# Layer 0's products half a quad further ahead, its chunks spread over four tiles, and known MLP parts in the last quad

**Trace summary.** How to read it: one execution, slowest core, us unless ns; L and a number is a source line. 1 busy time by engine, 2 the same in 40 slices (tenths; PEclk the granted TensorE clock), 3 DMA queues, 4 the chain that set the end, 5 groups by cost and what they waited for, 6 DMA issues and landing times. The chain is left out here.

```text
span 742.3 us, 10090 instructions
## 1 busy us (share of the span) xinstructions
PE 677.3 (91%) x2631; PEld 484.4 (65%) x2631; DVE 471.2 (63%) x954; ACT 540.5 (73%) x1939; POOL 460.0 (62%) x445
## 2 busy tenths in 40 slices
PE   3248799999999999999999999999999999998998
PEld 3144577777777676777776767676767777774443
DVE  4114567777877777777777676777777777784000
ACT  2024679797979797979797979798888888894002
POOL 6721658687878777777878686868686646431000
PEclk9559899999999999999999999999999999997999
DMA  5405504040403030303131312122121213300000
GB/s 195 149 16 152 158 2 95 2 94 2 94 3 93 4 92 4 92 4 92 4 92 5 91 8 78 18 69 28 56 40 44 50 41 122 139 1 0 0 1 0
DMA packets 103772, 41.40 MB, mean 56 GB/s; under 512 B 86961, under 2 KB 90033, under 8 KB 103074
## 3 DMA queue, kind: packets, MB, share of 16 engines
q1 hardware_dynamic: 98594, 39.47, 20.8%
q0 software_dynamic: 5120, 1.29, 1.7%
HBM read 11.29 MB, written 2.59 MB: 19 GB/s over the span
## 5 line engine op out<-in xcount | busy, mean ns | idle before, releaser
L415 ACT ACTIVATE prod<-ps_y,xt 128x128 f32<-128x128 f32 x1792 | 496.6, 438 | 90.5 <-PE ps_y L659 82.1
L657 PE MATMUL ps_y<-w_hi,x_hi 128*128 128x512 f32 (+1 forms) x640 | 308.1, 481 | 16.0 <-issue 7.8
L659 PE MATMUL ps_y<-w_hi,x_lo 128*128 128x512 f32 (+1 forms) x640 | 249.4, 390 | 0.0
L658 PE MATMUL ps_y<-w_lo,x_hi 128*128 128x512 f32 (+1 forms) x640 | 249.1, 389 | 0.0
L323 POOL TENSOR_TENSOR prod<-prod 128x512 f32<-128x512 f32 x128 | 165.8, 1295 | 133.7 <-ACT prod L415 132.4
L529 DVE SCALAR_TENSOR_TENSOR prod<-ps_y,xt,prod 128x128 f32<-128x128 f32 x576 | 165.0, 344 | 63.9 <-PE ps_y L659 63.6
L298 POOL DMA_INDIRECT rows<-in_table,index x160 | 152.8, 955 | 42.7 <-issue 35.9
L657 PEld LDWEIGHTS ps_y<-w_hi,x_hi 128*128 128x128 f32 x640 | 120.8, 189 | 71.9 <-issue 35.9
L536 DVE TENSOR_REDUCE prod<-prod 128x128 f32<-128x1536 f32 x64 | 112.2, 1753 | 69.2 <-ACT prod L415 42.5
L658 PEld LDWEIGHTS ps_y<-w_lo,x_hi 128*128 128x128 f32 x640 | 120.9, 189 | 47.1 <-issue 25.5
L659 PEld LDWEIGHTS ps_y<-w_hi,x_lo 128*128 128x128 f32 x640 | 120.6, 188 | 25.3
(11 more groups left out here) (62 smaller groups left out, 252.4 us busy)
## 6 DMA issues: line engine op xcount, KB each, us to landing
room<-room SPq DMA_DIRECT2D x80, 234.0 KB
room<-room SPq DMA_DIRECT2D x48, 78.0 KB
emb_room<-rows SPq DMA_DIRECT2D x180, 5.0 KB
rows<-in_table,index POOLq DMA_INDIRECT x160
g_all<-in_L_rec_W SPq DMA_DIRECT2D x1, 2496.0 KB
room<-room SPq DMA_DIRECT2D x16, 156.0 KB
w2t_dram<-g_all SPq DMA_DIRECT2D x1, 2496.0 KB
room<-w2t_dram SPq DMA_DIRECT2D x1, 2496.0 KB, 8.9
```

Of the source, the lines that this page charges most:

```text
L415: ins = nc.scalar.activation(prod[:, SLOT[k] + m // 2, :, m % 2], ps_y[:, g % YBANKS, m * H:(m + 1) * H], ACT.Copy, scale=xt[:, q % 2, ti, ...
L657: nc.tensor.matmul(y, hi, w1_hi[:, cols], start=True, stop=False)
L658: nc.tensor.matmul(y, hi, w1_lo[:, cols], start=False, stop=False)
L659: nc.tensor.matmul(y, lo, w1_hi[:, cols], start=False, stop=True).then_inc(y_made, 1)
```

**Timings so far.**

| what | before |
|---|---|
| time, median of 3 runs | 744.68 us (744.41 to 748.7) |
| the profiled execution's own time | 744.08 us |
| its span | 742.3 us |
| TensorE (PE) busy | 677.3 us, 91% |
| ScalarE (ACT) busy | 540.5 us, 73% |
| VectorE (DVE) busy | 471.2 us, 63% |
| GpSimd (POOL) busy | 460.0 us, 62% |

**Task.**

```python
X0 = e                                  # 512 x 39 x 16, gathered from 39 tables
Xi = X0
for W, b in Ws:                         # three layers of 128 outputs
    Wr = W.reshape(H, F0, Fi)
    Xi = einsum('hjk,bjd,bkd->bhd', Wr, X0, Xi) + b
    res.append(Xi.sum(axis=2))
z = concatenate(res, axis=1)            # 512 x 384
h = concatenate([z, dense_ctx], axis=1) # 512 x 400
h = maximum(h @ W_top1 + b_top1, 0)     # 512
h = maximum(h @ W_top2 + b_top2, 0)     # 256
y = h @ W_top3
```

**Modification.** For quads after the first, the seven chunks of the next quad are summed behind groups 0, 4 and 8 of tile 0, groups 1 and 8 of tile 1, group 8 of tile 2 and group 2 of tile 3. The products of chunks 0 and 1 are made at the end of the quad before; rows are repeated in tile 1, turned and kept in tile 2. The windows get a semaphore apart from the shared rows. In the last quad four matmuls of the MLP that depend on known inputs alone go behind group 3 of each tile; the first layer's other known parts follow the last tile, into banks that are free earlier, and r3 is computed ahead of the part of g_all that waits on nothing new. The core of the diff:

```diff
-MULTIPLIED_IN = {(1, 0): range(0, 1), (1, 1): range(1, 4), (2, 0): range(4, 5), (2, 1): range(5, CHUNKS)}
-GATHERED_IN = {(0, 0): range(0, 1), (0, 1): range(1, 5), (3, 0): range(5, 6), (3, 1): range(6, GATHERS)}
-REPEATED_IN = (2, 1)
-SUMMED_AFTER = {(1, 8): 0, (2, 0): 1, (2, 2): 2, (2, 4): 3, (2, 6): 4, (2, 9): 5, (3, 1): 6}
+MULTIPLIED_IN = {(0, 0): range(2, 3), (0, 1): range(3, 4), (1, 0): range(4, 5), (1, 1): range(5, 6),
+                 (2, 0): range(6, CHUNKS)}
+MULTIPLIED_AHEAD = {(3, 1): range(0, 2)}
+GATHERED_IN = {(0, 1): range(0, 2), (1, 1): range(2, 4), (2, 1): range(4, 8), (3, 0): range(8, 9),
+               (3, 1): range(9, GATHERS)}
+REPEATED_IN = (1, 1)
+TURNED_AFTER, KEPT_AFTER = (2, 4), (2, 6)
...
+SUMMED_AFTER = {(0, 0): 0, (0, 4): 1, (0, 8): 2, (1, 1): 3, (1, 8): 4, (2, 8): 5, (3, 2): 6}
+FIRST_SUMMED_AFTER = {(1, 8): 0, (2, 0): 1, (2, 2): 2, (2, 5): 3, (2, 7): 4, (2, 9): 5, (3, 2): 6}
+MLP_AFTER = {(0, 3): (0, 0), (1, 3): (1, 0), (2, 3): (0, 1), (3, 3): (1, 1)}
...
+        ps_h1 = [ps_tr[:], ps_x1[:], ps_y[:, 0, :], ps_y[:, 1, :]]
+        ps_r3 = ps_y[:, 2, :]
+        ps_h2 = [ps_y[:, 3, :], ps_y[:, 4, :]]
+        ps_out = ps_g[0:1, :]
...
             def multiply(q, c):
                 if c == 0:
-                    wait(pool, shifted[q % 2], 16 * MOVES * ((q + 1) // 2))
+                    wait(pool, shared[q % 2], 16 * SPC * ((q + 1) // 2))
+                    wait(pool, z_used, CHUNKS * (q - 1) + 1)
+                if c == 1:
+                    wait(pool, cut[q % 2], 16 * (CHUNKS - 1) * ((q + 1) // 2))
...
-                    if g == 3 and ti == 3 and q + 1 < QUADS:
+                    if g == 4 and ti == 3 and q + 1 < QUADS:
                         keep_x1(q + 1)
...
+            def known_mlp1(m, part):
+                if (m, part) == (0, 0):
+                    pe.wait_ge(late_mlp, 64)
+                    pe.wait_ge(bd_made, QUADS)
+                    pe.wait_ge(x1_lo_made, QUADS)
+                    pe.wait_ge(r1_made, QUADS)
+                if (m, part) == (0, 1):
+                    pe.wait_ge(r1_done, 1)
+                w, z = (wt1[0:C, 3, m * P:(m + 1) * P], dense_t[:]) if part == 0 else (wt1[:, 0, m * P:(m + 1) * P], r1[:])
+                nc.tensor.matmul(ps_h1[m], w, z, start=part == 0, stop=False)
...
-            pe.wait_ge(act_step, ACT_STEPS * TILES)
-            pe.wait_ge(dve_step, DVE_STEPS * TILES)
-            mlp1(3, C, dense_t[:], True, False)
-            pe.wait_ge(r1_done, 1)
-            mlp1(0, P, r1[:], False, False)
+            for m in range(2, MC1):
+                if m == 2:
+                    pe.wait_ge(dve_step, DVE_STEPS * (TILES - 1) + DVE_DONE[YBANKS])
+                else:
+                    pe.wait_ge(act_step, ACT_STEPS * (TILES - 1) + ACT_GROUPS.index(YBANKS + 1) + 1)
+                for part in range(2):
+                    known_mlp1(m, part)
             sum_d(TILES - 1)
             pe.wait_ge(late_w2, 16)
             pe.wait_ge(g_kept, TILES)
-            mlp1(1, P, g_all[:, F, :], False, False)
+            pe.wait_ge(act_step, ACT_STEPS * TILES)
             for j in range(F):
-                ins = nc.tensor.matmul(ps_x1[:], w2t[:, j * H:(j + 1) * H], g_all[:, j, :],
-                                       start=j == 0, stop=j == F - 1)
+                ins = nc.tensor.matmul(ps_r3, w2t[:, j * H:(j + 1) * H], g_all[:, j, :], start=j == 0, stop=j == F - 1)
             ins.then_inc(r3_summed, 1)
+            for m in range(MC1):
+                nc.tensor.matmul(ps_h1[m], wt1[:, 1, m * P:(m + 1) * P], g_all[:, F, :], start=False, stop=False)
             pe.wait_ge(r3_made, 1)
```

More of the change, by code:

```diff
@@ L28 @@
 REP = SPC * F
-MOVES = SPC + CHUNKS - 1
 XROWS = REP + CHUNKS - 1
@@ L63 @@
 REDUCTIONS = 2
-MULTIPLIED_IN = {(1, 0): range(0, 1), (1, 1): range(1, 4), (2, 0): range(4, 5), (2, 1): range(5, CHUNKS)}
-GATHERED_IN = {(0, 0): range(0, 1), (0, 1): range(1, 5), (3, 0): range(5, 6), (3, 1): range(6, GATHERS)}
-REPEATED_IN = (2, 1)
-SUMMED_AFTER = {(1, 8): 0, (2, 0): 1, (2, 2): 2, (2, 4): 3, (2, 6): 4, (2, 9): 5, (3, 1): 6}
+MULTIPLIED_IN = {(0, 0): range(2, 3), (0, 1): range(3, 4), (1, 0): range(4, 5), (1, 1): range(5, 6),
[5 more added lines that the diff above has]
+TURNED_AFTER, KEPT_AFTER = (2, 4), (2, 6)
+FIRST_MULTIPLIED_IN = {(1, 0): range(0, 1), (1, 1): range(1, 4), (2, 0): range(4, 5), (2, 1): range(5, CHUNKS)}
+FIRST_REPEATED_IN = (2, 1)
+FIRST_TURNED_AFTER, FIRST_KEPT_AFTER = (3, 0), (3, 1)
+FIRST_GATHERED_IN = {(0, 0): range(0, 1), (0, 1): range(1, 5), (3, 0): range(5, 6), (3, 1): range(6, GATHERS)}
+SUMMED_AFTER = {(0, 0): 0, (0, 4): 1, (0, 8): 2, (1, 1): 3, (1, 8): 4, (2, 8): 5, (3, 2): 6}
+FIRST_SUMMED_AFTER = {(1, 8): 0, (2, 0): 1, (2, 2): 2, (2, 5): 3, (2, 7): 4, (2, 9): 5, (3, 2): 6}
 SUM_D_AFTER = 6
+MLP_AFTER = {(0, 3): (0, 0), (1, 3): (1, 0), (2, 3): (0, 1), (3, 3): (1, 1)}
 HALF = FIRST[GROUPS // 2] * H
@@ L197, in build @@
         emb_turned, x0_made = sem("emb_turned"), sem("x0_made")
-        shifted = [sem("shifted_0"), sem("shifted_1")]
+        shared = [sem("shared_0"), sem("shared_1")]
+        cut = [sem("cut_0"), sem("cut_1")]
         first_shared = sem("first_shared")
@@ L267, in _ @@
                 sp.wait_ge(x0_made, q + 1)
-                share_rows(q, shifted[q % 2])
+                share_rows(q, shared[q % 2])
                 for c in range(1, CHUNKS):
-                    cut_window(q, c, shifted[q % 2])
+                    cut_window(q, c, cut[q % 2])
                 if q + 1 < QUADS:
@@ L312, in multiply @@
                 if c == 0:
-                    wait(pool, shifted[q % 2], 16 * MOVES * ((q + 1) // 2))
+                    wait(pool, shared[q % 2], 16 * SPC * ((q + 1) // 2))
+                    wait(pool, z_used, CHUNKS * (q - 1) + 1)
+                if c == 1:
+                    wait(pool, cut[q % 2], 16 * (CHUNKS - 1) * ((q + 1) // 2))
                 r = chunk_rows(c)
                 window = bz[0:r, c, :] if c else x0[0:r, q % 2, :]
-                if c == 0:
-                    wait(pool, z_used, CHUNKS * (q - 1) + 1)
                 nc.gpsimd.tensor_tensor(bz[0:r, c, :], window, xa[0:r, :], ALU.mult).then_inc(z_made, 1)
@@ L341, in between @@
                 if q + 1 < QUADS:
-                    for c in MULTIPLIED_IN.get((ti, part), ()):
+                    for c in (MULTIPLIED_IN if q > 0 else FIRST_MULTIPLIED_IN).get((ti, part), ()):
                         multiply(q + 1, c)
-                if q + 2 < QUADS and (ti, part) == REPEATED_IN:
-                    repeat_rows(q + 2)
+                if q + 2 < QUADS:
+                    if (ti, part) == (REPEATED_IN if q > 0 else FIRST_REPEATED_IN):
+                        repeat_rows(q + 2)
+                    for c in MULTIPLIED_AHEAD.get((ti, part), ()):
+                        multiply(q + 2, c)
                 if q + 3 < QUADS:
@@ L348, in between @@
                         make_index(q + 3)
-                    for g in GATHERED_IN.get((ti, part), ()):
+                    for g in (GATHERED_IN if q > 0 else FIRST_GATHERED_IN).get((ti, part), ()):
                         gather(q + 3, g)
@@ L433, in _ @@
                         keep_xt(q + 1)
-                    if g == 3 and ti == 3 and q + 1 < QUADS:
+                    if g == 4 and ti == 3 and q + 1 < QUADS:
                         keep_x1(q + 1)
-                    if g == 6 and (T == 0 or ti == 3 and q + 2 < QUADS):
-                        keep_x0(1 if T == 0 else q + 2)
+                    if (T, g) == (0, 6):
+                        keep_x0(1)
+                    if q + 2 < QUADS and (ti, g) == (KEPT_AFTER if q > 0 else FIRST_KEPT_AFTER):
+                        keep_x0(q + 2)
                     if g == 7 and T > 0:
@@ L443, in _ @@
             act.wait_ge(r3_summed, 1)
-            nc.scalar.activation(r3, ps_x1[:], ACT.Identity, bias=b02_sum[:, 1:2]).then_inc(r3_made, 1)
+            nc.scalar.activation(r3, ps_r3, ACT.Identity, bias=b02_sum[:, 1:2]).then_inc(r3_made, 1)
             for m in range(MC1):
                 act.wait_ge(h1_summed, m + 1)
-                nc.scalar.activation(h1[:, m, :], ps_y[:, m, :], ACT.Relu, bias=bt1[:, m:m + 1]).then_inc(h1_made, 1)
+                nc.scalar.activation(h1[:, m, :], ps_h1[m], ACT.Relu, bias=bt1[:, m:m + 1]).then_inc(h1_made, 1)
             for m in range(MC2):
                 act.wait_ge(h2_summed, m + 1)
-                src = ps_y[:, YBANKS - 1, :] if m == 0 else ps_g[:]
-                nc.scalar.activation(h2[:, m, :], src, ACT.Relu, bias=bt2[:, m:m + 1]).then_inc(h2_made, 1)
+                nc.scalar.activation(h2[:, m, :], ps_h2[m], ACT.Relu, bias=bt2[:, m:m + 1]).then_inc(h2_made, 1)
             act.wait_ge(y_summed, 1)
-            nc.scalar.copy(y_row[0:1, :], ps_tr[0:1, :]).then_inc(y_out, 1)
+            nc.scalar.copy(y_row[0:1, :], ps_out).then_inc(y_out, 1)
         @block.vector
@@ L566, in _ @@
                     spread(q + 1)
```

(44 more changed lines are left out.)

**Outcome.** New time over old: 1.0464, so slower.

The changed kernel is slower: 780.21 us, median of ten runs (776.36 to 782.94), beside 745.15 us for the kernel before. The ratio is 1.0464, 95% interval 1.0435 to 1.0493. The profiled executions have spans of 774.6 and 742.3 us.

What follows compares the result with a forecast made beforehand. TensorE was taken to set the pace over the steady quads. From 744.7 us, the loop's +8.2 and the tail's -7.6 gave 745.3, rounded down to 744 us; range 735 to 751.

Steps and rivals of the forecast that it cites:

- the gain of spreading: Steady quads: seven chunks over four tiles remove all 14.2 us of TensorE's waits on VectorE's scaled products and on issue.
- the length of the wait: Start of quads 1 to 14: TensorE waits about 1.6 us each for VectorE's sum over ps_x1, 22.4 us.
- the loop thus loses 22.4 - 14.2 = 8.2 us: Loop of tiles: added waits for ps_x1, 22.4 us, less TensorE's removed waits, 14.2 us, make it 8.2 us longer.
- The tail: Behind the tiles: sum_d 10.5 us earlier, less 3.7 in the last quad; 0.8 hidden at r3; together -7.6 us.
- The other side: VectorE's sum over ps_x1 about 1 us sooner, stall 0.8 us, kernel about 734 us; faster by over 1%: 0.23.

**Why the prediction was wrong.**

The main cause of the slowdown is the wait of TensorE at the start of 14 quads for VectorE's sum over ps_x1 (32.5 us in the trace), together with the lower clock that follows it (18.6 us). Moving that one sum ahead on VectorE, with all the rest of the change in place, took the kernel from 780.2 to 731.7 us. The parts, each the difference of two kernels' times:

| part | from | us |
|---|---|---|
| MLP part alone | 743.8 to 736.4 | -7.5 |
| layer 0 spread over four tiles as well, the sum moved ahead so that nobody waits for it | 736.4 to 731.7 | -4.6 |
| the sum at its old place, its wait filled with ten useless matmuls | 731.7 to 761.6 | +29.9 |
| the wait left empty, so that the clock falls behind it | 761.6 to 780.2 | +18.6 |
| together | 743.8 to 780.2 | +36.4 |

The changed kernel was timed beside the kernel before at 745.15 us, the others beside it at 743.81, and the intervals of the second row's two runs overlap (ratios 0.9844 to 0.9928 and 0.978 to 0.9878), so that small parts are less sure than the two large ones. One more fall of the clock, behind a wait of 3.09 us for GpSimd at 120.87, is in the 18.6 us. Set against the forecast's terms, the clock makes 18.6 us of the miss, the gain of spreading 9.6 (14.2 forecast, 4.6 measured), and the length of the wait 7.5 (22.4 forecast, 29.9 measured).

**The wait: right place, right count, too small.** Layer 0's first chunk, chunk 0, now comes at the start of a quad and overwrites the one bank ps_x1. The forecast had TensorE wait there for VectorE's sum over that bank in quads 1 to 14, about 1.6 us each, 22.4 us. The trace of the changed kernel has exactly these 14 waits, 32.5 us, 2.3 us each. The 1.6 us was read from the kernel before, where the sum ended at 533.84 and TensorE left group 0 at 532.25. But in that stretch TensorE also turned rows between groups 4 and 5, 0.69 us from 526.93 on (first row below, before), and the change moves this out of the tile; behind group 4 the next group now starts at once (last row, after):

```profile
526.93 0.94 PE L584 MATMUL ps_tr<-ident,emb_room 128*123 128x128 f32 x4
527.62 0.48 PE L657 MATMUL ps_y<-w_hi,x_hi 128*128 128x512 f32 x1
...
475.18 0.40 PE L683 MATMUL ps_y<-w_hi,x_hi 128*128 128x512 f32 x1
```

So TensorE now arrives sooner: from the end of group 4 to the end of group 0 it took 5.32 us before (526.93 to 532.25) and 4.80 us after (475.18 to 479.98). The sum ends later: 6.91 us behind the end of group 4 before, 7.37 us after (482.55). The difference grows from 1.6 to 2.6 us in these two quads, one of each trace. Why the sum ends later was not isolated. The change's later place for ScalarE's copy of ps_x1 was not to blame: with the copy put back alone the kernel took 790.7 us and the waits came to 40.3 us.

**The clock: missing.** The forecast charged a wait with its length and nothing else. This is the step that failed: "the loop thus loses 22.4 - 14.2 = 8.2 us". Behind twelve of the 14 waits the granted clock was 0.50 to 0.65 for 4.3 us, and the matmuls of layer 1 stood 0.43 us apart instead of 0.23. With ten useless matmuls put into each wait, chunk 0 came no earlier, the clock stayed at 1.00, and the kernel took 761.6 instead of 780.2 us. A sign of it stood in the profile before: behind the tiles TensorE waited 2.1 us, and the 16 passes that followed took 0.77 us each, where the next 8 took 0.46; the granted clock was 0.61 there, from 676 to 689 us (the wait, and the stretch with the columns of the windows: length, busy time and instructions of PE, PEld, DVE, ACT and POOL, granted clock, DMA share, GB/s):

```profile
PE ps_y L687 <- DVE prod L529: 2.1, 1, 2.1
676.00:689.00 13.00, 12.73 (x18) 4.83 (x18) 2.27 (x3) 0.00 (x0) 0.00 (x0) 0.61 0.00 0
```

The forecast used the 0.77 and the 0.46 us for the tail and drew nothing from them for the loop. The same profile had waits that cost no clock: twelve of 1.07 to 1.34 us, one in each of twelve quads, were all followed by 1.00. The forecast's 1.6 us lies between the two, so the profile before gave a warning and not the price. Of the mechanism the Trainium skill says (TensorE: Matmul & The Clock Gate, Part 1: The HAM clock gate): "the default state is throttled, and activity releases the throttle". This case's trace agrees: behind the wait that ended at 482.64 the clock was 0.62 and the matmuls 0.43 us apart, and from 487 us on, with TensorE busy all the time, it was 1.00 and they were 0.23 us apart. The Trainium skill's section on HAM oscillation (same title) describes a loop in which every pass waits, about 3 to 5 us there, and then starts slow; here the waits were shorter, 1.89 to 2.50 us, and twelve of 14 were followed by a slow start.

**The gain of spreading: too large.** All 14.2 us of TensorE's waits on VectorE and on issue, about 1 us a quad, were taken to vanish. They did vanish from the list, but with the sum moved ahead the loop was only 3.3 us shorter than with the MLP part alone, and the kernel 4.6 us faster; a quad in the middle of the loop took 37.57 us instead of 38.06 (medians), about half of the forecast gain. TensorE's idle time in the loop fell by 6.6 us only, because a new wait of 0.39 us for GpSimd's product stands in twelve quads and one of 3.01 us in another, and its busy time rose by 3.3 us, for which the runs show no cause.

**The tail: right.** 7.6 us were forecast; the MLP part alone made the kernel 7.5 us faster. By the traces the tail lost 11.4 us (10.5 + 0.8 = 11.3 forecast), and the last quad took 3.7 us more with the four matmuls in it (3.7 forecast). One detail differs: in the changed kernel the eight passes behind the tiles ended 1.0 us after VectorE's last reduction (722.04 against 721.04), so they were not wholly hidden behind it.

**The other side.** The strongest case against the forecast was given as a wait of half the length and a time of 734 us. The miss came from the other direction: a longer wait that also costs the clock.

**What to carry to other kernels.**

When a piece of work is moved ahead, look up who frees the buffer that it overwrites, and where that stands in its own engine's order; here one instruction of 0.68 us, standing behind 2.6 us of other work, cost 48.5 us. A wait on TensorE inside a loop is to be priced with the matmuls behind it as well: here, at about 2.3 us a wait, 18.6 us came on top of 29.9 us, while the waits of 1.07 to 1.34 us of the kernel before were followed by the full clock. And a distance read from the trace of before holds only if nothing else in that stretch moves, so list every piece of the change that lies in it before using it.

**What the runs showed of the hardware that I had not expected.**

The clock fell behind waits of about 2 us, but not behind all of them, and the length alone does not decide. In the changed kernel a wait of 1.89 us was followed by 4.3 us at 1.00 (153.70) in one quad and at 0.60 (316.30) in another. With ScalarE's copy of ps_x1 put back behind group 3, one wait of 2.30 us was followed by 1.00 and thirteen of 2.28 to 2.98 us by 0.50 to 0.67. A wait of 3.01 us for GpSimd was followed by 0.50 with the sum moved ahead, and one of 3.06 us by 1.00 with the useless matmuls in the other waits. The place of the fall varies too: in the changed kernel it came behind the wait in seven of the twelve quads (as at 482.64: 1.00 from 480.00 to 482.70, 0.62 from 482.70 to 487.00) and within the last 0.6 us of the wait in the other five, as here, in the wait that ended at 439.96 and the 4.3 us behind it (columns of the windows):

```profile
437.46:439.96 2.50, 0.00 (x1) 0.04 (x1) 2.50 (x6) 2.50 (x11) 1.72 (x3) 0.88 0.01 3
439.96:444.26 4.30, 4.30 (x8) 2.78 (x9) 1.55 (x1) 1.04 (x5) 0.74 (x1) 0.50 0.07 3
```

What decides beside the length was not tried.
